# GpSimd waits for each block's row copies to land before it sends the next block's

**Trace summary.** How to read it: one execution, slowest core, us unless ns; L and a number is a source line. 1 busy time by engine, 2 the same in 40 slices (tenths; PEclk the granted TensorE clock), 3 DMA queues, 4 the chain that set the end, 5 groups by cost and what they waited for, 6 DMA issues and landing times. The chain is left out here.

```text
span 2335.7 us, 43533 instructions
## 1 busy us (share of the span) xinstructions
PE 2091.1 (90%) x17338; PEld 1091.6 (47%) x17338; DVE 1778.7 (76%) x2260; ACT 1424.3 (61%) x2766; POOL 505.9 (22%) x756
## 2 busy tenths in 40 slices
PE   7589999999999999999999999999873389999994
PEld 5233333344444443444444333333462368887773
DVE  6476899999998878999999887775393256666666
ACT  5234677778888877788888888888420133333331
POOL 2000001110111101101011100000426405666661
PEclk9755899999999999999999999999785699999997
DMA  6814110112411111511111101000463223333336
GB/s 231 233 28 64 33 41 26 52 60 39 79 50 45 32 32 43 93 45 34 43 46 47 62 22 37 14 11 2 145 239 110 81 66 104 112 113 113 112 114 241
DMA packets 120812, 180.74 MB, mean 77 GB/s; under 512 B 15793, under 2 KB 80306, under 8 KB 119842
## 3 DMA queue, kind: packets, MB, share of 16 engines
q1 hardware_dynamic: 111904, 154.45, 23.2%
q0 software_dynamic: 6720, 19.01, 2.2%
q10 hardware_dynamic: 1986, 4.51, 0.5%
HBM read 99.92 MB, written 77.60 MB: 76 GB/s over the span
## 5 line engine op out<-in xcount | busy, mean ns | idle before, releaser
L775 DVE TENSOR_REDUCE mx<-S 128x2 f32<-128x1024 f32 (+3 forms) x1152 | 1279.7, 1135 | 202.7 <-PE S L688 130.2
L756 ACT ACTIVATE prob<-ST 128x512 f32<-128x512 f32 (+3 forms) x2304 | 1169.4, 559 | 354.3 <-PE ST L709 309.3
L723 PE MATMUL O<-prob,V 128*17 128x256 f32 (+1 forms) x8704 | 688.3, 389 | 0.2 <-POOL prob L666 0.2
L688 PE MATMUL S<-K,Q 48*128 48x512 f32 (+3 forms) x2304 | 571.8, 495 | 33.1 <-DVE mx L775 21.7
L709 PE MATMUL ST<-Q,K 49*128 49x512 f32 (+3 forms) x2304 | 491.9, 423 | 35.7 <-ACT prob L756 30.2
L688 PEld LDWEIGHTS S<-K,Q 48*128 48x128 f32 x2304 | 224.6, 192 | 472.8 <-issue 298.3
L666 POOL TENSOR_SCALAR_AFFINE_SELECT prob<-prob 128x512 f32<-128x512 f32 x128 | 81.6, 637 | 1210.4 <-ACT prob L756 1210.4
L709 PEld LDWEIGHTS ST<-Q,K 49*128 49x128 f32 x2304 | 224.3, 191 | 138.0 <-ACT prob L756 104.5
L723 PEld LDWEIGHTS O<-prob,V 128*17 128x17 f32 x8704 | 145.6, 96 | 287.0 <-issue 278.0
L1554 ACT ACTIVATE sg<-hg 128x512 f32<-128x512 f32 x92 | 55.2, 600 | 164.9 <-PE hu L1486 148.3
L1660 DVE TENSOR_TENSOR alo<-sg,ahi 128x512 fp32r<-128x512 f32 x92 | 93.2, 1013 | 68.4 <-ACT ahi L1558 60.8
(11 more groups left out here) (235 smaller groups left out, 1781.4 us busy)
## 6 DMA issues: line engine op xcount, KB each, us to landing
cwb<-cwt SPq DMA_DIRECT2D x76, 256.0 KB, 5.1
lists<-wbd SPq DMA_DIRECT2D x132, 138.0 KB, 2.2
Q<-qs SPq DMA_DIRECT2D x192, 64.0 KB, 2.4
xs<-lists SPq DMA_DIRECT2D x19, 552.0 KB
K<-ks SPq DMA_DIRECT2D x18, 512.0 KB, 15.4
qs<-hl SPq DMA_DIRECT2D x16, 512.0 KB, 4.5
ks<-hl SPq DMA_DIRECT2D x16, 512.0 KB, 4.3
wraw<-in_wcat SPq DMA_DIRECT2D x54, 128.0 KB, 2.2
```

Source lines behind the costliest of these rows:

```text
L688: ins = pe.matmul(out[:, ab, 0:w], Q[g, n % QR, p, r * P:(r + 1) * P], K[G % 2][g, p, c * BW:c * BW + w], start=True, stop=not diag)
L723: ins = pe.matmul(O[32 * a:32 * a + VC, c0:c1], V[:, G, k, VC * a:VC * (a + 1)], prob[:, s % NP, a, c0:c1], start=s in FIRST and h == 0, s ...
L756: act.activation(prob[:, s % NP, 2 * p + ab, c0:BW], ST[u % ST_BANKS][:, c0:BW], ACT.Exp).then_inc(s_exp, 1)
L775: dve.tensor_reduce(mx[:, n % 2, a:a + step + 1:step, c], S[slot % S_RING][:, :, 0:w], AX_X, ALU.max).then_inc(s_free, 1)
```

**Starting point.**

- median of 3 runs: 2336.74 us (2316.68 to 2351.57)
- the profiled execution's own time: 2337.97 us
- its span, from the first to the last instruction: 2335.7 us
- granted TensorE clock over the span: 0.926
- busy: PE, DVE, ACT, POOL: 90%, 76%, 61%, 22%
- of the span: `prepare` and `attend`: 0 to 1668 us
- `project`: 1668 to 1760 us
- `experts`: 1760 to 2336 us

**Task.**

```python
logits = xf @ gate_w.T
scores = sigmoid(logits)
...
_, gidx = top_k(g_scores, TG)            # 2 of 4 groups of experts for each token
...
_, topk_idx = top_k(masked, K)           # 4 of the 8 experts of these two groups
...
y = einsum('nei,ne,ehi->nh', act, cw, Wd)
shared = silu(xf @ Ws_g.T) * (xf @ Ws_u.T) @ Ws_d.T
y = y + shared
```

**Patch.** Before the first copy of every block but the first, POOL waits until the semaphore of the block before shows that all eight of its copies have landed (16 for each of `TG * TPB` = 8 copies). Nothing else is changed, and no instruction changes its place.

```diff
 def scatter(pool, t, d, g):
     for n in range(QT * g, QT * (g + 1)):
+        if n and n % TPB == 0:
+            pool.wait_ge(t["s_sent"][n // TPB - 1], 16 * TG * TPB)
         for k in range(TG):
             pool.indirect_dma_start(d["lists"], bass.IndirectOffsetOnAxis(ap=t["rows"][:, n, k:k + 1], axis=0),
                                     t["xe"][:, n, :], None).then_inc(t["s_sent"][n // TPB], 16)
```

**Effect.** Faster: a run takes 1.4% less time than it did.

The changed kernel takes 2297.28 us (median of 20 runs), the kernel before 2334.43 (20 runs): ratio 0.9855, 95% interval 0.9828 to 0.9882, some 34 us less. The ratio compares the fast runs of both kernels; the two medians, over all runs, lie 37 us apart. The forecast of 2338 and its range both missed it.

A forecast was written before the change was run, and what follows sets the result against it. Six shared blocks, made late by results announced late while the copies run, were taken to set the tiles' start. 10.1 us of waits, all covered, and 0 from late announcements: 2337.97 + 0 = 2338 us, range 2302 to 2356.

The forecast's parts named there:

- The price of a wait: On POOL between blocks: landing 1.46 plus wake-up 0.28 less ordinary gap 0.30, so 1.44 us; seven cost 10.1, all covered.
- Between these ends I take 0, by the rows nearest to a pause: Late announcements during the copies: between +10.1 us (lateness moves with the copies) and −44 us (pauses cure it), 0 chosen.
- the indirect effect: What seven POOL pauses do to results announced late between engines while the copies run; put at 0.
- The other row: Behind the last copy, ACT's late Silu started only after 6.4 us of empty DMA engines; a pause is a third of that.
- The right end: Start of the tiles: pauses cure the lateness, tiles start when the last copy has landed, 1854.7 instead of 1898.6, −44 us.
- the third rival: Lateness during the copies goes altogether, as a pile-up never forms: −44 us, 2294 us; chance 0.10.
- first: Rival at PE's wait before its first two `down`s: lateness lasts as long as the copies, 10.1 us slower, 2348; chance 0.25.
- second: Rival in the shared blocks: pauses let results through, about one half per pause, 15 us faster, 2323; chance 0.20.
- fourth: Rival on POOL: the wait itself is announced late, 12.49 us each, 2371; decides from 7.7 us a wait; chance 0.05.
- a sign of error: At SP's first list load: it should still follow DVE's begin of block 5; SP waiting for the copies would prove the forecast wrong.

The follow-up runs named there:

- half_rows: Kernel before, no waits, copies carrying only the first 128 of 276 columns into a list of their own: 138.5 us from first copy to first list load.
- direct_copies: Kernel before, no waits, POOL sending the 64 copies as plain DMAs to consecutive rows: 81.1 us from first copy to first list load.
- last_three_waits: Changed kernel with waits only before blocks 5, 6 and 7: 132.7 us from first copy to first list load, ratio 1.0024 against the kernel before.
- pause_no_wait: Changed kernel with three scratch fills between blocks instead of each wait: 97.2 us from first copy to first list load, ratio 0.9844 against the kernel before.

**Why the prediction was wrong.**

**What bounded the kernel** was read rightly: six shared blocks made late by the copies, with a chain that went through DVE and not through the copies. The runs now show what the earlier trace rows only suggested, that the copies cause the lateness; the path stays open.

**The price of a wait** was nearly right where nothing else disturbs it. The gap was put at 1.46 + 0.28 = 1.74 us; the shortest three are 1.75, 1.75 and 1.77. Those in the middle, beside the other engines' work, go up to 3.07, and some copies became longer (the longest two, 1.90 and 1.95 us, start 0.1 us behind one of DVE's steps in `begin`), so the row of copies grew by 16.2 us and not by 10.1. The Trainium skill's fixed cost of about 2.0 us ("DMA: Bandwidth & Descriptors", section "Anatomy of one DMA — SWDGE (gpsimd) path") gave an estimated 14 for the seven. The seven gaps add up to 14.83, so here that was nearer than the one landing that the sum went by, 7 × 1.74 = 12.2.

**The step that failed** is "Between these ends I take 0, by the rows nearest to a pause": the indirect effect, put at 0, measured −37.6 us with the longer row of copies in it. The row was the 1.50 us without DMA at 1835.50. It was no pause of POOL, whose timeline has

```profile
1834.78 1.90 POOL L1229 DMA_INDIRECT lists<-big,rows  x1 [0.30 <-issue]
```

so POOL was issuing a copy until 1836.68, for 1.20 of the 1.50 us. The runs show that quiet DMA engines are not what helps: fewer bytes changed nothing (half_rows), and busier DMA engines came without the lateness (direct_copies). It also lay late. Pauses of POOL after forty and forty-eight copies free next to nothing (last_three_waits); pauses of the same length from the beginning keep the lateness from growing (pause_no_wait). So a late stretch without DMA, with POOL at work, was taken as the measure of regular early pauses. The other row, 6.4 us of quiet behind the last copy, was likewise taken behind 64 copies without a break.

**The right end was among the bounds.** −44 assumed a row of copies 10.1 us longer with the tiles starting when its last copy has landed. Put in the measured 16.2 and it is −44 + 6.1 = −37.9; the stretch measured −37.6. This was the third rival, given 0.10 and left outside the range, and its condition, that "a pile-up never forms", is what happened. What was held against it, that POOL still issues for 10.3 of every 11.8 us, was no argument: the runs with spread fills show that between 1.29 and 1.61 us a copy lies the whole way from all of the lateness to none.

**The other rivals** fell: the lateness does not follow the copies' length (first), a pause does not pass on one half each (second), and no wait cost 7.7 us (fourth; the longest was 3.07). That 2% is about what a measurement can tell was too coarse: the interval is 0.5% wide. The text named as a sign of error that SP would wait for the copies; it did.

**What to carry to other kernels.**

When engines that should be busy start late, with no work between, while GpSimd sends indirect DMAs one behind the other, try a wider distance between the sends, from the first one on: it is a change of a few lines. In this one kernel the slack had to be enough and early. In pauses between blocks 8 to 16 us bought 37 to 42, and 6.8 us 15.6; spread evenly, 9.2 us bought 26.8; late, 6.9 us bought 6.1. More than that only lengthened the row that then set the end. And where a sum rests on one row taken from a system that is already backed up, ask what that row would be if the backlog had never formed.

**What the runs showed of the hardware that was not expected.**

- While indirect copies started 1.2 to 1.3 us apart on POOL, hand-overs between PE, ACT and DVE came late: ACT's two copies 31 and 42 us behind PE's turn, and PE's first `down` behind a wait of 45.42 us. At 1.61 us apart they did not, and at 1.44 us about half of the delay was left (111.9 us to the first list load, between 81.1 with plain copies and 138.8).
- It does not depend on what they carry: 276 or 128 columns, 128 or 64 rows gave 138.8, 138.5 and 141.8 us. Plain DMAs from the same engine, 0.54 us apart, did no such thing.
- An indirect copy of 64 rows keeps POOL for 901 ns, one of 128 rows of 128 columns for 966, one of 128 whole rows for 985: the issue hardly depends on the rows.
